# Two 64-column transfers moved from SyncE's queue to ScalarE's first instructions

## The chip, the cores and the metric

The kernel runs on one Trainium2 chip, on all 8 of its cores at once. Each core computes 256 of the 2048 output rows, and no core waits for another. The metric is device time in microseconds, that of the slowest core. Each core has five engines with a queue of instructions each: TensorE (PE in the rows), VectorE (DVE), ScalarE (ACT), GpSimd (POOL) and SyncE (SP). SyncE computes nothing here; it asks for transfers between device memory and the core's on-chip memory. ScalarE can ask for transfers too, in a queue of its own.

## The reference

A transformer block on `x` of 1 x 2048 x 1024 in float32: attention with one head of 256, and a gated feed-forward part.

```
x = x + layernorm(attn(layernorm(x)))      # qkv = n @ Wqkv + b; softmax(q k^T / 16) v; @ Wo + bo
x = x + layernorm(ffn(layernorm(x)))       # (silu(n @ W_gate^T) * (n @ W_up^T)) @ W_down^T
```

## The kernel before

Every float32 product is made of three products of halves: a tile is cast to a high half (mostly by ScalarE), the rest is its low half (mostly by VectorE), and TensorE adds high x high, high x low and low x high in one accumulator. Each core gets `x` with its own 256 rows first. The rows stand in 16 tiles of 128 rows; tiles 0 and 1 are the core's own.

The start, on which this change acts, runs as follows.

- **SyncE** asks for all loads in one fixed order (lines 321 to 334): own tile 0 in two halves of 512 columns, own tile 1 in two halves (line 323, `rows_raw<-x`, 256 KB each), `wq` in two halves of four chunks (line 325, `wq_raw<-wq`, 512 KB each), `wkt` in two halves (line 327, 512 KB each), a small bias, then row tiles 2 and 3 and the blocks `xt` of the transposed `x`. Each load adds 16 to a semaphore when all of it has landed. `own_loaded[t][h]` is that of half h of own tile t, `wq_loaded[h]` that of half h of `wq`.
- **VectorE** takes the statistics of own tile 0 (`x_stats_of`, lines 652 to 660, each half after its `own_loaded`), normalizes it (line 714) when GpSimd has the root (lines 383 and 385), then takes the statistics of own tile 1, and normalizes that.
- **TensorE** first makes 32 transposes of nothing (line 962), then transposes the two normalized tiles (line 955).
- **ScalarE** has in its queue, in this order: the high half of tile 0's transposes (line 433), the high half of `wq`'s first four chunks (`wq_half_high(0)`, line 437, after `wq_loaded[0]`), the high half of tile 1's transposes, and `wq_half_high(1)`; then the halves of `wkt` (lines 453 and 458) and of `q` (line 463). An instruction there does not start before the one ahead of it.
- TensorE's products for `q` (lines 983 and 988) start when the high halves of both tiles and of `wq`'s first half are there. Then it transposes row tile 2 (line 955) and multiplies `q` with `wkt` (lines 949 to 951). ScalarE casts `q` only behind the second half of `wkt`, whose mean VectorE takes when it has landed (lines 732 to 736).

After that TensorE computes scores, the weighted sum of the rows, the projections and the feed-forward part. The score loop takes `xt` from a ring of six buffers, and SyncE asks for the next piece when TensorE has used an old one.

Of the kernel before, what the change touches and what calls it, by code (L numbers as in the profile page):

```python
# [27 lines left out]
D = 256  # L28
# [5 lines left out]
BANK = 512  # L34
# [28 lines left out]
XT = PIECES * BLOCKS  # L63
POOL_PIECES = (5, 7, 9, 11, 13)
EARLY_ITEMS = 2
SHARED_ROWS = 8
FIRST_ROWS = (8, 4)

# [22 lines left out]
def transformer_block(nc, x, xt, wq, wkt, wv, wo, bqkv, bo, wffn, out):  # L91
# [5 lines left out]
    def at(name, kb, shape, dt=F32):  # L97
        return nc.alloc_sbuf_tensor_at(name, [P] + shape, dt, offset=base + int(kb * KB))
# [3 lines left out]
    rows_raw = at("rows_raw", 0, [TILES, C])  # L102
# [11 lines left out]
    wq_raw, wq_low = at("wq_raw", 64, [KC, D]), at("wq_low", 64, [KC, D], F32R)  # L114
# [84 lines left out]
    own_loaded = [[sem(f"own_loaded{t}_{h}") for h in range(HALF)] for t in range(QT)]  # L199
    x_loaded = {t: sem(f"x_loaded{t}") for t in range(QT, TILES)}  # L200
    wq_loaded = [sem(f"wq_loaded{h}") for h in range(HALF)]
# [42 lines left out]
    def cols(i, width=P):  # L244
        return slice(i * width, (i + 1) * width)

    def rows_high(t):
        return rows_high_a[:, t, :] if t < 8 else rows_high_b[:, t - 8, :]

    def piece(p):  # L250
        return slice(KP * p, KP * p + KP)

    def xt_split(part, g, columns):

        return xt_first[:, 2 * g:2 * g + 2, 1 - part, :, columns]

    def first_bank(t, g):

        return 2 * t + g if t < QT else 6 + g
# [19 lines left out]
    def wait_piece_used(engine, j):  # L279

        b, p = divmod(j, PIECES)
        if p == PIECES - 1:
            engine.wait_ge(s_ready, QT * (b + 1))
        else:
            engine.wait_ge(xt_used, (PIECES - 1) * b + p + 1)
# [6 lines left out]
    def wait_slot_free(engine, n):  # L292

        before = n - SLOTS
        if before < GU_ITEMS:
            c, which = before // 4, before % 4 // 2
            engine.wait_ge(gu_ready, 2 * group(c, QT - 1) + (1 + which if c < FULL else 2))
        else:
            engine.wait_ge(item_used, before - GU_ITEMS + 1)

    def item_cols(n):

        return 4 * 2 * REST if 4 * FULL <= n < GU_ITEMS else ITEM

    def rows_given_up(s):

        return 2 * s + 2 + (1 if 2 * s + 2 > SHARED_ROWS else 0)

    with nc.Block() as block:

        @block.sync
        def _(sp):
            def load_rows(t):
                sp.dma_start(rows_raw[:, t, :], x[cols(t), :]).then_inc(x_loaded[t], 16)

            def load_xt(j):
                if j >= RING:
                    wait_piece_used(sp, j - RING)
                sp.dma_start(xt_raw[j % RING][:], xt[j // PIECES, :, piece(j % PIECES), :]).then_inc(xt_loaded[j % RING], 16)

            for t in range(QT):
                for h in range(HALF):
                    sp.dma_start(rows_raw[:, t, cols(h, BANK)], x[cols(t), cols(h, BANK)]).then_inc(own_loaded[t][h], 16)  # L323
            for h in range(HALF):
                sp.dma_start(wq_raw[:, 4 * h:4 * h + 4, :], wq[:, 4 * h:4 * h + 4, :]).then_inc(wq_loaded[h], 16)
            for d in range(KD):
                sp.dma_start(wkt_raw[:, d, :], wkt[:, d, :]).then_inc(wkt_loaded[d], 16)
            sp.dma_start(bqkv_sb[:], bqkv[:, :, :]).then_inc(bqkv_loaded, 16)
            load_rows(2)
            load_rows(3)  # L330
            load_xt(4)
            load_xt(5)
            for t in range(4, 10):
                load_rows(t)
            for j in range(RING, XT):
                load_xt(j)
                if j - RING < 6:
                    load_rows(10 + j - RING)
            sp.wait_ge(s_ready, QT * BLOCKS)
            sp.dma_start(wv_raw[:, :, LOW, :], wv[:, :, :]).then_inc(wv_loaded, 16)  # L340
            sp.wait_ge(pt_ready, BLOCKS)
            sp.dma_start(bo_sb[:], bo[:, :]).then_inc(bo_loaded, 16)
            sp.dma_start(x_res[:], x[cols(0), :]).then_inc(res_loaded[0], 16)
            for n in range(ITEMS):
                if n == EARLY_ITEMS:
                    sp.wait_ge(pv0_done, 1)
                    sp.dma_start(wo_raw[:], wo[:, :, :]).then_inc(wo_loaded, 16)
                if n == SLOTS:
                    sp.wait_ge(nt_ready, HALF)
                    sp.dma_start(x_res[:], x[cols(1), :]).then_inc(res_loaded[1], 16)  # L350
                s = n % SLOTS
                if n < SLOTS:
                    sp.wait_ge(pv1_done, rows_given_up(s))
                else:
                    wait_slot_free(sp, n)
                if n < ITEMS - 1:
                    sp.dma_start(w_raw[s][:, 0:item_cols(n)], wffn[n, :, 0:item_cols(n)]).then_inc(item_loaded[s], 16)
                else:
                    sp.dma_start(w_raw[s][:, 0:C], wffn[n, :, 0:C]).then_inc(item_loaded[s], 16)
                    for rows in (slice(0, LAST_ROWS), slice(LAST_ROWS, P)):  # L360
                        sp.dma_start(w_raw[s][rows, C:2 * C], wffn[n, 0:LAST_ROWS, C:2 * C]).then_inc(item_loaded[s], 16)
            for q in range(QT):
                for h in range(HALF):
                    if q == QT - 1 and h == 0:
                        continue
                    sp.wait_ge(out_done if h == 0 else out_summed, q + 1)
                    sp.dma_start(out[cols(q), cols(h, BANK)], x1[q][:, cols(h, BANK)]).then_inc(out_stored, 16)
            sp.wait_ge(out_stored, 16 * QT * HALF)
# [54 lines left out]
        def _(act):  # L423
# [3 lines left out]
            def pieces_spread(bank):  # L427
                return ps[:, bank, :].rearrange("p (a k t) -> p a k t", a=2, k=2)

            def first_columns_high(i):  # L430
                for g in range(2):
                    act.wait_ge(first_ready, 2 * i + g + 1)
                    act.copy(xt_split(HIGH, g, cols(i)), pieces_spread(first_bank(i, g))).then_inc(first_high, 1)

            def wq_half_high(h):
                act.wait_ge(wq_loaded[h], 16)
                act.copy(wq_high[:, 4 * h:4 * h + 4, :], wq_raw[:, 4 * h:4 * h + 4, :]).then_inc(wq_highed, 1)

            def high_piece(j):
# [29 lines left out]
            def row_high(t):  # L469
# [5 lines left out]
                act.wait_ge(x_mean_negated, t + 1)  # L475
                act.activation(rows_high(t), rows_raw[:, t, :], ACT.Identity, bias=x_neg_mean[:, t:t + 1]).then_inc(rows_highed, 1)

            first_columns_high(0)
            wq_half_high(0)
            first_columns_high(1)  # L480
            wq_half_high(1)
            first_wkt_mean()
            for d in range(KD):
# [66 lines left out]
            def scale_output(q, h):  # L550
# [4 lines left out]
                else:  # L555
                    act.wait_ge(pv1_done, SHARED_ROWS + 1 if h == 0 else TILES + 1)
                act.activation(o_sb[q][:, cols(h, BANK)], ps[:, 4 + 2 * q + h, :], ACT.Copy, scale=inv_sum[:, q:q + 1]).then_inc(o_copied, 1)
# [19 lines left out]
            def item_high(n):  # L577
                s = n % SLOTS
                act.wait_ge(item_loaded[s], 16 * (n // SLOTS + (1 if n < ITEMS - 1 else 3)))
                act.copy(w_high[s][:, 0:item_cols(n)], w_raw[s][:, 0:item_cols(n)]).then_inc(w_highed, 1)  # L580
# [16 lines left out]

            for n in range(EARLY_ITEMS):
                item_high(n)
# [45 lines left out]
        def _(dve):  # L645
# [6 lines left out]
            def x_stats_of(t):  # L652
                if t >= QT:
                    dve.wait_ge(x_loaded[t], 16)
                for h in range(HALF):
                    if t < QT:
                        dve.wait_ge(own_loaded[t][h], 16)
                    dve.bn_stats(x_stats[:, t % (2 * TPB), h, :], rows_raw[:, t, cols(h, BANK)]).then_inc(x_stats_done, 1)  # L658
                dve.wait_ge(x_stats_done, HALF * (t + 1))
                dve.bn_aggr(x_moments[:, :, t], x_stats[:, t % (2 * TPB), :, :]).then_inc(x_moments_done, 1)  # L660
# [62 lines left out]
            x_stats_of(0)  # L723
            norm_own(0)
            x_stats_of(1)
            first_columns_low(0)
            norm_own(1)
# [139 lines left out]
            def item_low(n):  # L867
                s = n % SLOTS
                dve.wait_ge(w_highed, n + 1)
                low(w_low[s][:, 0:item_cols(n)], w_raw[s][:, 0:item_cols(n)], w_high[s][:, 0:item_cols(n)]).then_inc(w_lowed, 1)  # L870
# [22 lines left out]

            for n in range(EARLY_ITEMS):
                item_low(n)
# [421 lines left out]
```

## Time and profile before

| what | us |
| --- | --- |
| median of 3 runs | 332.34 (330.49 to 333.85) |
| profiled execution, its time | 334.13 |
| its span on the slowest core (core 2) | 332.3 |
| spans of the 8 cores | 327.4 to 332.3 |
| TensorE busy in that span | 316.7 (95%) |
| VectorE, ScalarE, GpSimd busy | 201.6, 145.5, 36.5 |

All rows are of one profiled execution, on core 2 where no core is named. Times run from the first instruction of a core. "span" is from its first to its last instruction. Where a row has a bracket, the number in it is the time that the engine sat idle ahead of that instruction, and behind the arrow stands what ended it. A row "SPq" is the asking for a transfer, not the transfer; "DMA" rows of the chain run from the asking to the landing.

### The profile page before, as it was taken

To read this page: it belongs to the slowest core of one execution; us is meant where nothing else is said; L and a number is where in the kernel's file an instruction comes from. 1 tells how busy PE (TensorE), PEld (TensorE's weight loads), DVE (VectorE), ACT (ScalarE), POOL (GpSimd) and SP (SyncE) were. 2 spreads that over 40 slices of the span, in tenths; PEclk is the share of its full clock that TensorE was granted. 3 is DMA by queue.
4 is the path that set the end of the run, shared out by engine and by line. 5 is a ranking of instruction groups with operands and counts; after the bars stand their busy time and mean duration, and the time that the engine had idled before them with its cause. 6 is when DMAs were issued, how large, how long until landed. Compare 5 with 4: busy or idle time off the path is not lost.

```text
span 332.3 us, 3775 instructions; the slowest of 8 cores (327.4 to 332.3 us)
## 1 busy us (share of the span) xinstructions
PE 316.7 (95%) x1524; PEld 264.0 (79%) x1524; DVE 201.6 (61%) x255; ACT 145.5 (44%) x160; POOL 36.5 (11%) x50
## 2 busy tenths in 40 slices
PE   8599999889999999999999999999999999999991
PEld 8499888668888878878788877888888988888881
DVE  3579797697899668579604587363561676522102
ACT  1757345746764452572214565451351572510001
POOL 2512145350000001003300000000000000001001
PEclk9899999999999999999999999999999999999997
DMA  6998999701634562950019990852824998500101
GB/s 142 291 305 272 233 264 272 247 2 44 209 106 149 177 203 94 282 195 0 0 51 319 304 336 3 321 183 74 282 88 158 291 289 259 144 0 2 64 0 63
DMA packets 12161, 55.82 MB, mean 168 GB/s; under 512 B 1392, under 2 KB 2416, under 8 KB 8176
## 3 DMA queue, kind: packets, MB, share of 16 engines
q1 hardware_dynamic: 12000, 55.32, 53.1%
q8 instruction: 12, 0.20, 0.2%
q10 hardware_dynamic: 144, 0.26, 0.2%
q14 instruction: 5, 0.04, 0.0%
HBM read 54.53 MB, written 1.05 MB: 167 GB/s over the span
## 4 chain that ended last, share of the span: by engine, by line
PE 78%; DMA 12%; ACT 4%; POOL 2%; DVE 1%; issue 1%; SPq 1%; DVEq 0%; ACTq 0%; POOLq 0%
PE ps L949 24%; PE ps L951 23%; PE ps L950 23%; DMA w_raw<-wffn 6%; DMA xt_raw<-xt 4%; PE ps L955 4%; DMA wq_raw<-wq 3%; PE ps L983 2%; ACT w_high L580 1%; POOL xt_low L290 1%; ACT xt_high L441 1%; PE ps L988 1%; PE ps L1104 1%; POOL scalars L385 1%; SPq L323 0%
## 5 line engine op out<-in xcount | busy, mean ns | idle before, releaser
L650 DVE TENSOR_TENSOR w_low<-w_raw,w_high 128x2048 fp32r<-128x2048 f32 (+1 forms) x33 | 74.2, 2254 | 28.5 <-ACT w_high L580 28.2
L580 ACT CAST w_high<-w_raw 128x2048 fp32r<-128x2048 f32 (+1 forms) x33 | 62.0, 1888 | 51.7 <-DMA w_raw<-wffn 51.7
L949 PE MATMUL ps<-w_high,n_t 128*128 128x512 f32 (+1 forms) x176 | 69.1, 393 | 0.2 <-DVE n_t L650 0.2
L951 PE MATMUL ps<-w_high,n_t 128*128 128x512 f32 (+1 forms) x176 | 67.8, 385 | 0.0
L950 PE MATMUL ps<-w_low,n_t 128*128 128x512 f32 (+1 forms) x176 | 67.7, 385 | 0.0
L949 PEld LDWEIGHTS ps<-w_high,n_t 128*128 128x128 f32 x176 | 33.1, 188 | 6.5 <-DVE n_t L650 0.6
L951 PEld LDWEIGHTS ps<-w_high,n_t 128*128 128x128 f32 x176 | 33.0, 188 | 6.5
L950 PEld LDWEIGHTS ps<-w_low,n_t 128*128 128x128 f32 x176 | 33.1, 188 | 5.9
L949 PE MATMUL ps<-w_high,h_t 128*128 128x512 f32 x84 | 32.9, 391 | 0.0
L951 PE MATMUL ps<-w_high,h_t 128*128 128x512 f32 x84 | 32.7, 389 | 0.0
L950 PE MATMUL ps<-w_low,h_t 128*128 128x512 f32 x84 | 32.7, 389 | 0.0
L390 POOL TENSOR_TENSOR scalars<-scalars 128x1 f32<-128x1 f32 x6 | 5.0, 834 | 246.8 <-DVE scalars L937 164.6
L950 PE MATMUL ps<-rows_low,probs_t 128*128 128x512 f32 x64 | 25.0, 390 | 0.0
L658 DVE BATCH_NORM_STATS2 scalars<-rows_raw 128x6 f32<-128x512 f32 x32 | 20.3, 674 | 4.8 <-DMA rows_raw<-x 4.8
L949 PE MATMUL ps<-xt_high,g_t 128*128 128x512 f32 x48 | 19.5, 406 | 2.1 <-POOL xt_low L290 1.6
L594 ACT CAST h_t<-ps 128x512 fp32r<-128x512 f32 x10 | 5.8, 582 | 29.7 <-PE ps L955 29.7
L951 PE MATMUL ps<-xt_high,g_t 128*128 128x512 f32 x48 | 18.8, 391 | 0.0
L950 PE MATMUL ps<-xt_low,g_t 128*128 128x512 f32 x48 | 18.7, 390 | 0.0
L935 DVE BATCH_NORM_STATS2 scalars<-ps 128x6 f32<-128x512 f32 x4 | 2.7, 694 | 26.3 <-PE ps L1250 26.3
L949 PEld LDWEIGHTS ps<-w_high,h_t 128*128 128x128 f32 x84 | 15.8, 188 | 3.2
L951 PEld LDWEIGHTS ps<-w_high,h_t 128*128 128x128 f32 x84 | 15.8, 188 | 3.2
L950 PEld LDWEIGHTS ps<-w_low,h_t 128*128 128x128 f32 x84 | 15.8, 188 | 3.2
(155 smaller groups left out, 496.0 us busy)
## 6 DMA issues: line engine op xcount, KB each, us to landing
w_raw<-wffn SPq DMA_DIRECT2D x30, 1024.0 KB, 8.4
rows_raw<-x SPq DMA_DIRECT2D x14, 512.0 KB, 12.9
xt_raw<-xt SPq DMA_DIRECT2D x12, 512.0 KB, 9.8
w_raw<-wffn SPq DMA_DIRECT2D x2, 768.0 KB, 5.9
rows_raw<-x SPq DMA_DIRECT2D x4, 256.0 KB, 4.7
wq_raw<-wq SPq DMA_DIRECT2D x2, 512.0 KB, 9.5
wkt_raw<-wkt SPq DMA_DIRECT2D x2, 512.0 KB, 12.0
wv_raw<-wv SPq DMA_DIRECT2D x1, 1024.0 KB, 6.1
```

The source lines that it names most:

```text
L290: engine.tensor_tensor(xt_low[i][:], xt_raw[i][:], xt_high[i][:].bitcast(F32), ALU.subtract).then_inc(xt_lowed[name], 1)
L385: pool.tensor_tensor(x_rstd[:, tiles], x_var_eps[:, tiles], minus_half[:, 0:n], ALU.pow).then_inc(x_rstd_done, n)
L390: pool.tensor_tensor(norm.var_eps[:], norm.moments[:, 1:2], eps[:, 0:1], ALU.add).then_inc(norm.eps_added, 1)
L580: act.copy(w_high[s][:, 0:item_cols(n)], w_raw[s][:, 0:item_cols(n)]).then_inc(w_highed, 1)
L594: act.copy(h_t[c][:, HIGH, :, cols(q)], spread(2 + gi % 2, 4)).then_inc(ht_high, 1)
L650: return dve.tensor_tensor(dst, src, high.bitcast(F32), ALU.subtract)
L658: dve.bn_stats(x_stats[:, t % (2 * TPB), h, :], rows_raw[:, t, cols(h, BANK)]).then_inc(x_stats_done, 1)
L949: pe.matmul(dst, stat(HIGH), mov(HIGH), start=first, stop=False)
L950: pe.matmul(dst, stat(HIGH), mov(LOW), start=False, stop=False)
L951: return pe.matmul(dst, stat(LOW), mov(HIGH), start=False, stop=last)
L955: last = pe.transpose(ps[:, bank, cols(j)], src[:, cols(first + j)], ident[:])
L983: pe.matmul(ps[:, 4 + d, 0:OWN], wq_high[:, k, cols(d)], xt_own(part, k), start=part == HIGH and k == 0, stop=False)
```

## The change

The first 64 columns of half 0 of own tile 1, and the first 64 columns of `wq`'s first chunk, are taken out of SyncE's transfers and asked for by ScalarE, as the first two instructions of its queue. Both are 128 runs of 256 bytes, 32 KB each. SyncE asks for the other 448 columns of that half, and for 960 of the 1024 columns of that half of `wq`, at the places in its order where the whole ones stood. The two semaphores now count to 32, so VectorE's statistics of own tile 1 wait for both parts, and so does ScalarE's cast of `wq`'s first half.

```diff
+LEAD = 64
 # SyncE
             for t in range(QT):
                 for h in range(HALF):
-                    sp.dma_start(rows_raw[:, t, cols(h, BANK)], x[cols(t), cols(h, BANK)]).then_inc(own_loaded[t][h], 16)
+                    here = slice(LEAD if t == 1 and h == 0 else h * BANK, (h + 1) * BANK)
+                    sp.dma_start(rows_raw[:, t, here], x[cols(t), here]).then_inc(own_loaded[t][h], 16)
             for h in range(HALF):
-                sp.dma_start(wq_raw[:, 4 * h:4 * h + 4, :], wq[:, 4 * h:4 * h + 4, :]).then_inc(wq_loaded[h], 16)
+                here = slice(LEAD if h == 0 else 4 * D, (4 * h + 4) * D)
+                sp.dma_start(wq_raw.rearrange("p k d -> p (k d)")[:, here], wq.rearrange("p k d -> p (k d)")[:, here]).then_inc(wq_loaded[h], 16)
 # ScalarE
             def wq_half_high(h):
-                act.wait_ge(wq_loaded[h], 16)
+                act.wait_ge(wq_loaded[h], 32 if h == 0 else 16)
...
+            act.dma_start(rows_raw[:, 1, 0:LEAD], x[cols(1), 0:LEAD]).then_inc(own_loaded[1][0], 16)
+            act.dma_start(wq_raw[:, 0, 0:LEAD], wq[:, 0, 0:LEAD]).then_inc(wq_loaded[0], 16)
             first_columns_high(0)
 # VectorE
-                        dve.wait_ge(own_loaded[t][h], 16)
+                        dve.wait_ge(own_loaded[t][h], 32 if t == 1 and h == 0 else 16)
```

At the head of SyncE's queue stood the four loads of the own tiles, the two of `wq` and the two of `wkt`:

```order
L311 UNCONDITIONAL_BRANCH
L323 DMA rows_raw<-x 128x512 x4
L325 DMA wq_raw<-wq 128x1024 x2
L327 DMA wkt_raw<-wkt 128x1024 x2
L328 DMA scalars<-bqkv 128x6
```

There now stands, in the changed kernel, whose line numbers are a few higher:

```order
L312 UNCONDITIONAL_BRANCH
L325 DMA rows_raw<-x 128x512 x2
L325 DMA rows_raw<-x 128x448
L325 DMA rows_raw<-x 128x512
L328 DMA wq_raw<-wq 128x960
L328 DMA wq_raw<-wq 128x1024
L330 DMA wkt_raw<-wkt 128x1024 x2
```

SyncE's transfers are as many as before and in the same order; the third and the fifth are narrower. At the head of ScalarE's queue stood the load of its function table (`ACT_TABLE_LOAD`) and the casts of the transposes and of `wq`:

```order
L422 UNCONDITIONAL_BRANCH
L433 ACT_TABLE_LOAD
L433 CAST xt_first<-ps 128x2x2x128 x2
L437 CAST wq_high<-wq_raw 128x1024
L433 CAST xt_first<-ps 128x2x2x128 x2
```

There now stands:

```order
L425 UNCONDITIONAL_BRANCH
L481 DMA rows_raw<-x 128x64
L482 DMA wq_raw<-wq 128x64
L436 ACT_TABLE_LOAD
L436 CAST xt_first<-ps 128x2x2x128 x2
L440 CAST wq_high<-wq_raw 128x1024
L436 CAST xt_first<-ps 128x2x2x128 x2
```

The two small transfers stand ahead of the table load, and nothing else has moved on ScalarE. The rows of the other engines are the same in both kernels.

## Rows read from the trace of the kernel before

**Rows 1.** Spans and granted clock of cores: core, us, mean granted TensorE clock.

```profile
core 2: 332.3 us, clock 0.988
core 4: 331.9 us, clock 0.994
```

**Rows 2.** Busy time by stretch: stretch, length, engines' busy us, PEclk, DMA share, GB/s.

```profile
22.20:332.30 310.10, 299.95 (x1420) 247.79 (x1419) 190.60 (x235) 135.59 (x147) 28.99 (x33) 0.99 0.51 163
```

**Rows 3.** Chain that ended last, in order of time: start, us, what.

```profile
0.72 0.38 SPq L323
...
2.57 9.16 DMA wq_raw<-wq
11.75 1.05 ACT wq_high L437
...
13.82 5.57 PE ps L983 x32
...
49.53 12.94 DMA xt_raw<-xt
```

**Rows 4.** Timeline of the start: start, us, engine line op, [idle before, releaser].

```profile
3.36 1.28 DVE L658 BATCH_NORM_STATS2 scalars<-rows_raw 128x6 f32<-128x512 f32 x2 [3.36 <-DMA rows_raw<-x]
...
8.34 1.07 ACT L433 CAST xt_first<-ps 128x512 fp32r<-128x512 f32 x2 [6.34 <-PE ps L955]
8.35 1.36 DVE L658 BATCH_NORM_STATS2 scalars<-rows_raw 128x6 f32<-128x512 f32 x2 [1.43 <-DMA rows_raw<-x]
...
11.61 1.11 PE L955 MATMUL ps<-ident,xn_own 128*128 128x128 f32 x8 [2.88 <-DVE xn_own L714]
```

**Rows 5.** Busy time by stretch, columns as in rows 2.

```profile
1.50:3.50 2.00, 1.99 (x10) 1.99 (x11) 0.14 (x1) 0.50 (x1) 0.00 (x0) 1.00 0.72 261
3.50:5.50 2.00, 2.00 (x11) 2.00 (x11) 1.36 (x3) 0.00 (x0) 0.38 (x2) 1.00 0.97 33
...
7.50:10.00 2.50, 1.24 (x12) 1.00 (x10) 1.62 (x4) 1.07 (x2) 0.00 (x0) 1.00 0.94 244
10.00:13.00 3.00, 1.11 (x8) 0.84 (x8) 2.02 (x4) 1.25 (x2) 1.27 (x5) 1.00 0.97 380
```

**Rows 6.** Transfers of the stretch from 2.0 to 3.5 us, all queues.

```profile
DMA packets 274, 0.50 MB, mean 335 GB/s; under 512 B 29, under 2 KB 29, under 8 KB 274
```

**Rows 7.** Line 323, its third transfer (half 0 of own tile 1): issue ns, landing us.

```profile
L323 SPq DMA_DIRECT2D rows_raw<-x x1: 424/424/424, 1.6 to 1.6; - x1
...
DMA to landing us min/median/max: 6.7/6.7/6.7
```

**Rows 8.** Line 642, ScalarE's only transfer before the change: issue ns, landing us.

```profile
L642 ACTq DMA_DIRECT2D out<-x x1: 376/376/376, 329.1 to 329.1; - x1
...
DMA to landing us min/median/max: 2.8/2.8/2.8
```

**Rows 9.** Chain that ended last on core 4, its start: start, us, what.

```profile
4.00 13.38 DMA wkt_raw<-wkt
```

**Rows 10.** Timeline of core 4: start, us, engine line op, [idle before, releaser].

```profile
8.10 0.69 DVE L658 BATCH_NORM_STATS2 scalars<-rows_raw 128x6 f32<-128x512 f32 x1
...
13.10 4.08 PE L983 MATMUL ps<-xt_first,wq_high 128*128 128x256 f32 x32 [0.71 <-ACT xt_first L433]
...
17.02 2.08 PE L988 MATMUL ps<-xt_first,wq_low 128*128 128x256 f32 x16
...
19.16 1.15 ACT L458 ACTIVATE wkt_high<-wkt_raw,wkt_neg_mean 128x1024 fp32r<-128x1024 f32 x1 [2.93 <-DVE wkt_neg_mean L736]
19.52 1.09 PE L955 MATMUL ps<-ident,rows_raw 128*128 128x128 f32 x8 [0.43 <-DMA rows_raw<-x]
...
21.24 0.39 PE L949 MATMUL ps<-q_t,wkt_high 128*128 128x256 f32 x1 [0.62 <-DVE q_t L743]
```

**Rows 11.** Busy time by stretch on core 2, columns as in rows 2.

```profile
14.00:16.00 2.00, 2.00 (x10) 2.00 (x11) 0.61 (x2) 1.97 (x4) 2.00 (x2) 0.50 0.96 189
```

## The prediction

> **What bounds the kernel now.** I read the page first, then the spans of the cores, the chain that ended last in order of time, the timeline of the first 22 us of core 2 (the slowest) and core 4 (the next), and a table of busy time by stretch. The cores that count are 2 and 4, with spans of 332.3 and 331.9 us [rows 1]. From 22.2 us on TensorE of core 2 is busy for 299.95 of 310.10 us [rows 2]: from there the kernel is bound by TensorE, and what the change can do is to let that stretch begin earlier or later. Transfers come back into the chain once, at 49.53 us, where a piece of `xt` takes 12.94 us to land [rows 3]. It is asked for when TensorE has used an old piece, so an earlier TensorE asks earlier; the shift is handed on as far as the transfers ahead of it in the queue are early too.
>
> The start is bound by arrivals, on the two cores in different ways. On core 2 the chain goes from the asking for `wq`'s first half at 2.57 us, 9.16 us until it lands at 11.73, a cast of 1.05, the casts of tile 1's transposes, and then the products for `q`, from 13.82 on [rows 3]. Own tile 1 is late too, as VectorE waits 1.43 us for it at 8.35 [rows 4], but that is not the end of the chain: TensorE transposes tile 1 from 11.61 on, for 1.11 us in two halves [rows 4], so the first half is there at about 12.2, and ScalarE is not through with `wq` before 11.75 + 1.05 = 12.80 [rows 3]. On core 4 the products for `q` are through at 17.02 + 2.08 = 19.10, and TensorE then waits 0.43 for row tile 2 and 0.62 for `q`; `q` is behind the second half of `wkt`, which lands at 4.00 + 13.38 = 17.38 [rows 9, 10]. On both cores it is the stream of transfers as a whole that is late.
>
> **Where the stream loses time.** The table by stretch shows a hole. From 2.0 to 3.5 us 335 GB/s arrive [rows 6], from 3.5 to 5.5 only 33, though the engines of the transfers are noted as busy for 0.97 of that time [rows 5]: few packets, each long under way. The hole stands at the third transfer in SyncE's queue, the first half of own tile 1. It lands 6.7 us after it was asked for [rows 7]; the first of tile 0 is asked for at 0.72 [rows 3] and lets VectorE start at 3.36, after 2.6 [rows 4]. At 335 GB/s the two microseconds would have carried 0.67 MB in place of 0.07, so the hole costs 2.0 x (1 - 33/335) = 1.8 us. A second, shallower place is the first half of `wq`, 244 GB/s from 7.5 to 10 us against 380 in the three microseconds behind it [rows 5]; it costs 2.5 x (1 - 244/380) = 0.9 us. These two places are the ones of which the change touches 64 columns ahead of time.
>
> **The change part by part.** *The two issues on ScalarE.* An issue there takes 376 ns [rows 8], so the table load starts 0.75 us later. ScalarE sits idle for 6.34 us ahead of its first cast [rows 4]; that covers it. Without this cover it would be 0.75. *The issues on SyncE* stay as many, and their costs the same. *The bytes* are the same, 64 KB of them on another queue. *The packets* are 256 more, for as many runs of 256 bytes. No row shows such runs by themselves. From below they cost their bytes, which SyncE no longer carries, so nothing; from above as much as the packets from 2.0 to 3.5 us: 274 of them in 1.5 us on 16 engines [rows 6] are 88 ns each, and 16 more on each engine would be 1.4 us. The packets of that stretch are nearly all of 2 KB, eight times the size, so I take a value near the lower end, 0.4 us (an estimate, about a quarter of the upper bound). *The waits for 32.* A transfer on ScalarE's queue landed after 2.8 us [rows 8], so the two parts, asked for from about 0.7 on, are in place at about 3.5 and 3.9 us, or 1.8 later if they meet the hole; VectorE wants tile 1 at 8.35 - 1.43 = 6.92 [rows 4], and the cast of `wq` comes later still. The added waits cost nothing.
>
> *The hole.* This is the term that decides. If the long first packets belong to the data, that is, if the first reading of a region is slow and a second one is not, the two small transfers pay for it from about 2 us on, beside tile 0, and SyncE's stream runs on through 3.5 us. The gain of the stream lies between 0 and 1.8 us for tile 1, and up to 0.9 more for `wq`. I take the whole 1.8 less the 0.4 for small packets, 1.4 us, and nothing for `wq`, whose slowness is spread over the transfer and does not stand at its first packets alone.
>
> What becomes of 1.4 us: on core 2 `wq` lands at 10.3, its cast ends at 11.4, tile 1's transposes (VectorE's 1.43 us of waiting gone) are there from 10.8 on, and the products start at 12.4 in place of 13.8. So span 332.3 - 1.4 = 330.9. On core 4 `wkt` lands 1.4 earlier, but TensorE is then the next to be late: VectorE had no wait ahead of tile 1 there (the row at 8.10 has no bracket [rows 10]), since tile 0 itself came late, so the products for `q` still end at 19.10, and with the transposes of row tile 2, 1.09, the next stage starts at about 20.2 in place of 21.24 [rows 10]. Core 4 gains some 1.05, to 330.85. The slowest core thus ends 1.4 earlier. The profiled execution took 334.13 us, 1.8 above its span and above the median of 332.34; 1.4 off either is 332.7 and 330.9, and I forecast for the median: 330.9 us.
>
> **The rivals.** *Nothing happens (332.3).* The hole may belong to the moment or to the place in SyncE's queue, not to the data. For this speaks that the stretch from 14 to 16 us is slow as well, at 189 GB/s [rows 11], in the second half of `wkt`, whose region the first half has been reading from by then. Against it speaks how sharp the hole is, and that it stands at the first transfer of a new tile. Then SyncE's third transfer, narrower by an eighth, waits just as long. The gain is 0, less 0.4 for small packets at the most: 332.3 to 332.7. A rule of the Trainium skill would make it this case: DMA: Bandwidth & Descriptors, section "Issuing engines are not separate DMA queues", says that transfers asked for by different engines run on the same 16 DMA engines and interleave, so that a second asking engine saves only the time to ask. By that rule the gain is nil, as SyncE asks just as often as before. The trace shows the rule's premise only in part, since in the start no second queue carries data.
>
> *The small transfers get in the way (333.7).* They are asked for at about 0.7, as early as SyncE's first [rows 3], and go through the same engines as tile 0. If their packets cost the upper bound of 1.4 us, or hold the engines while they wait for their own first reading, and the hole stays where it is, everything behind is later by up to 1.4. On core 2 tile 0 alone could be 1.43 late unnoticed, VectorE's wait would be shorter by it; what counts is the stream, `wq` on core 2 and `wkt` on core 4, which have no slack, so it decides as soon as the stream is late by more than the 0.4 above: 332.3 + 1.4 = 333.7. Against it speaks that the semaphore writes, the 29 packets under 512 bytes from 2.0 to 3.5 us, did not keep that stretch from 335 GB/s [rows 6]. DMA: Bandwidth & Descriptors, section "Rules for kernel authors", counts transfers under 64 KB as mostly overhead, which would speak for this rival; no row here shows one of that size by itself.
>
> *A higher clock as well (329.4).* On core 2 the clock was at half, 1.2 of 2.4 GHz, from 14 to 16 us [rows 11], behind waits of TensorE of which the longest was 2.88 us [rows 4], and the 32 products took 5.57 us; on core 4 they took 4.08 [rows 3, 10]. With less waiting core 2 may keep the full clock, for 1.5 us more. But then `wkt` or core 4 is the later, so the slowest core gains only a part; with a gain for `wq` too I put this at 3 us in all at the most, 329.4.
>
> **How the numbers follow.** Forecast 0.45 (its own range 330.3 to 331.6), nothing 0.32, slower 0.15, more by the clock 0.08. About 1%, 3.3 us, is what a measurement of this kernel can tell from no change: 329.0 or less, 335.7 or more. None of the four cases reaches that by its own sum; only the spread of the runs (330.5 to 333.9 before) takes them there, mostly the last case. So faster 0.06, same 0.90, slower 0.04. The range holds the forecast, nothing, most of the slower case and of the faster one: 329.5 to 333.6.
>
> **What the profile of the changed kernel would show.** If right: between 3.5 and 5.5 us well over 150 GB/s in place of 33; half 0 of tile 1 landed about 5 us after its asking or sooner, no wait of VectorE ahead of tile 1's statistics on core 2; `wq`'s first half landed at some 10.3 us, `wkt`'s second at some 16; the first product for `q` at 12.4. If nothing happens, the hole is at the same place with the same depth. If they are in the way, tile 0 lands later than 3.4 us and the hole is as long as before. The forecast is wrong if the hole moves to another transfer, `wq` above all, and the stream ends as late as before.

## The result, and the profile after

The change made the kernel slower. The median of 20 runs is 335.48 us (333.87 to 336.85) against 332.91 (330.49 to 335.63) of the kernel before in the same comparison: ratio 1.0075, 95% interval 1.0059 to 1.0092, some 2.5 us. That is outside the range, on the other side than forecast, and within the 1% of "no change". Some executions fall in a slower state of the chip, whatever the kernel, and the ratios and means here leave them out.

The spans of the cores, after (core, us, mean granted TensorE clock):

```profile
core 1: 330.0 us, clock 0.986
core 2: 328.3 us, clock 0.992
core 3: 331.3 us, clock 0.985
core 4: 327.5 us, clock 0.996
core 5: 332.3 us, clock 0.983
core 6: 326.4 us, clock 0.997
core 7: 333.6 us, clock 0.979
```

Cores 2 and 4, the slowest two of before [rows 1], have short spans now (328.3 and 327.5); cores 7, 5 and 3 are the slowest. That holds for these two executions: in the 20 of the changed kernel each of the eight cores is the slowest two or three times. The mean over all eight is nearly the same here, 329.95 before and 329.73 after, and the cores have come apart. That the mean stands still does not repeat: where both kernels ran side by side on one chip (`after_again` below, 15 executions of before and 6 of the changed kernel), it went from 328.94 to 330.68, and the slowest core from 330.91 to 333.67.

The chain that ended last, after, on core 7 (start, us, what):

```profile
0.72 4.63 DMA rows_raw<-x
5.38 1.30 DVE scalars L663 x2
...
8.93 1.20 DVE scalars L663 x2
...
11.52 2.95 DVE xn_own L719 x2
14.52 1.13 PE ps L960 x4
15.67 0.59 ACT xt_first L436
16.31 6.81 PE ps L988 x32
23.12 1.92 PE ps L993 x16
```

Before, it began with `wq`'s landing, and the products for `q` ran from 13.82 on for 5.57 us [rows 3]. Now it begins with own tile 0: the first half lands 4.63 us after its asking, at 5.35, where VectorE of core 2 began at 3.36 [rows 4]. From there VectorE is never idle for long, and the one piece that is out of proportion is the normalization of tile 1 at 11.52: two instructions, 2.95 us. The timeline of the same core shows what stands beside it (start, us, engine line op, [idle before, releaser]):

```profile
5.38 1.29 DVE L663 BATCH_NORM_STATS2 scalars<-rows_raw 128x6 f32<-128x512 f32 x2 [5.38 <-DMA rows_raw<-x]
...
7.93 1.00 DVE L719 TENSOR_SCALAR xn_own<-rows_raw,scalars 128x512 f32<-128x512 f32 x2 [1.02 <-POOL scalars L388]
...
11.44 3.02 DVE L719 TENSOR_SCALAR xn_own<-rows_raw,scalars 128x512 f32<-128x512 f32 x2
11.66 2.52 POOL L403 TENSOR_TENSOR wq_low<-wq_raw,wq_high 128x1024 fp32r<-128x1024 f32 x1
...
14.52 1.12 PE L960 MATMUL ps<-ident,xn_own 128*128 128x128 f32 x4 [1.55 <-DVE xn_own L719]
...
16.31 6.81 PE L988 MATMUL ps<-xt_first,wq_high 128*128 128x256 f32 x32 [0.67 <-ACT xt_first L436]
```

Tile 0's two halves are normalized in 1.00 us, tile 1's in 3.02. At 11.66, while the first half of tile 1 is in work, GpSimd begins its subtraction for the low half of `wq`'s first chunk (line 403); of the four instructions of line 719 on this core the shortest lasts 536 ns, the middle 543, and the longest, the second half of tile 1, 2570. TensorE waits 1.55 us for that last one, then begins `q` at 16.31. On core 4 the subtraction begins 0.81 us after the normalization, behind the start of its second half; the second half is no longer for it (540 ns), and the subtraction takes 2.41 us, for 2.37 on core 0:

```profile
10.79 0.99 DVE L719 TENSOR_SCALAR xn_own<-rows_raw,scalars 128x512 f32<-128x512 f32 x2
...
11.60 2.41 POOL L403 TENSOR_TENSOR wq_low<-wq_raw,wq_high 128x1024 fp32r<-128x1024 f32 x1 [0.56 <-ACT wq_high L440]
```

All cores, put together from their timelines and landings (us; "took" is the pair of line 719 for tile 1):

| core | tile 0 whole, before | after | tile 1 normalized after, from | took | subtraction from | first `q` product, before | after |
| --- | --- | --- | --- | --- | --- | --- | --- |
| 0 | 3.95 | 5.43 | 10.92 | 0.99 | 12.13 | 13.55 | 13.33 |
| 1 | 4.82 | 5.61 | 11.10 | 3.02 | 11.32 | 13.78 | 15.97 |
| 2 | 3.92 | 5.20 | 10.69 | 0.99 | 11.84 | 13.82 | 13.10 |
| 3 | 4.60 | 6.40 | 11.89 | 3.03 | 12.12 | 13.46 | 16.76 |
| 4 | 4.78 | 5.29 | 10.79 | 0.99 | 11.60 | 13.10 | 13.19 |
| 5 | 4.20 | 6.31 | 11.80 | 3.02 | 12.02 | 13.01 | 16.67 |
| 6 | 4.76 | 4.84 | 10.33 | 1.00 | 11.88 | 13.04 | 12.82 |
| 7 | 3.99 | 5.95 | 11.44 | 3.02 | 11.66 | 12.97 | 16.31 |

Three things are to be seen. Tile 0 is later on every core, 5.63 in the mean for 4.38. In three of the four pairs of neighbours (0 and 1, 2 and 3, and so on) one core is 1.0 to 1.2 us later than the other; before, that was 0.6 to 0.9 in all four. And on the four cores where the subtraction begins within 0.5 us of the normalization, the two meet (VectorE's second half waits), and `q` begins about 3 us later than on the other four. Their spans are 330.0 to 333.6 us, those of the other four 326.4 to 328.4. Before the change they met nowhere: the subtraction began 0.6 to 1.9 us too late for that.

Now the stream of transfers. Busy time by stretch, columns as in [rows 2], on core 7 of after, and then on core 2 of after:

```profile
2.00:3.50 1.50, 1.50 (x9) 1.50 (x9) 0.00 (x0) 0.93 (x1) 0.00 (x0) 1.00 0.57 107
3.50:5.50 2.00, 2.00 (x11) 2.00 (x11) 0.12 (x1) 0.00 (x0) 0.00 (x0) 1.00 1.05 238
```

```profile
2.00:3.50 1.50, 1.50 (x9) 1.50 (x9) 0.00 (x0) 0.93 (x1) 0.00 (x0) 1.00 0.53 186
3.50:5.50 2.00, 2.00 (x11) 2.00 (x11) 0.95 (x2) 0.00 (x0) 0.00 (x0) 1.00 1.17 204
```

The 33 GB/s of 3.5 to 5.5 us [rows 5] are gone on core 2, but so are the 335 from 2.0 to 3.5 [rows 6]. By the same view of all eight cores the means are 291 GB/s from 2.0 to 3.5 and 118 from 3.5 to 5.5 before, 162 and 231 after. That is, from 2.0 to 5.5 us, 0.67 MB before and 0.71 after, some 30 KB more, 0.1 us's worth at 335 GB/s. The low rate has moved from tile 1, which can wait, into tile 0. The transfers of core 7 from 2.0 to 3.5 us by queue (packets, MB, share of 16 engines; q1 is SyncE's, q10 ScalarE's), after:

```profile
DMA packets 114, 0.16 MB, mean 107 GB/s; under 512 B 41, under 2 KB 41, under 8 KB 114
...
q1 hardware_dynamic: 73, 0.15, 54.1%
q10 hardware_dynamic: 41, 0.01, 2.8%
```

The small packets take 0.028 x 1.5 x 16 / 41 = 16 ns each of an engine. SyncE's take 0.541 x 1.5 x 16 / 73 = 178 ns, where they took 80 on this core before (264 packets, 87.7%). So it is not the small packets' own time; on this core tile 0's packets are longer under way beside them. So they are on cores 3 and 5, which have tile 0 latest (179 and 223 ns). On the other five cores SyncE's packets take 81 to 85 ns, as before the change (78 to 93 there); but in the same stretch only 127 to 157 of them run, for 196 to 274 before, and both queues together keep the engines busy for 51 to 65% of the time, for 72 to 89% before. What holds them back there, the rows don't show. SyncE's queue on core 2 of after, from 2.0 to 3.5 us:

```profile
q1 hardware_dynamic: 133, 0.25, 44.7%
```

Part of the loss may be paid back. Busy time from 55 to 70 us, before on core 2 and after on core 7:

```profile
55.00:70.00 15.00, 12.94 (x59) 9.88 (x58) 12.16 (x21) 9.38 (x11) 8.22 (x6) 1.00 0.60 181
```

```profile
55.00:70.00 15.00, 14.97 (x71) 12.05 (x70) 14.83 (x23) 9.29 (x12) 6.96 (x5) 1.00 0.54 191
```

TensorE stood for 2.06 us behind the late `xt` before [rows 3]; the later core finds its pieces there, 0.03. On the four cores where the two engines meet it is 0.02 us in the mean, for 1.16 on the same cores before. In that trace `q`'s 3 us are thus not all in the end; in `after_again` the four such cores still stand for 0.81 us in the mean, so this is a reading of one execution.

### The profile page after: what moved, and what is told of

Its sections match the earlier page's. It is cut to its first block, busy times and chain, and to the rows that moved or that the text cites. A ratio compares the mean times of both kernels' runs of the same rounds, so it can differ in the third digit from the quotient of the medians.

```text
span 333.6 us, 3777 instructions; the slowest of 8 cores (326.4 to 333.6 us)
## 1 busy us (share of the span) xinstructions
PE 317.9 (95%) x1524; PEld 264.9 (79%) x1524; DVE 207.2 (62%) x255; ACT 145.6 (44%) x160; POOL 36.4 (11%) x50
## 3 DMA queue, kind: packets, MB, share of 16 engines
HBM read 54.53 MB, written 1.05 MB: 167 GB/s over the span
## 4 chain that ended last, share of the span: by engine, by line
PE 79%; DVE 12%; DMA 4%; issue 2%; ACT 1%; POOL 1%; DVEq 0%; POOLq 0%; ACTq 0%
PE ps L954 24%; PE ps L956 23%; PE ps L955 23%; DVE scalars L663 5%; PE ps L960 4%; DMA wo_raw<-wo 2%; PE ps L988 2%; DVE xt_low L291 2%; DMA rows_raw<-x 1%; DVE xn_own L719 1%; DVE rows_low L675 1%; DVE scalars L665 1%; POOL scalars L388 1%; DVE wo_low L655 1%; DVE probs L684 1%
```

## The experiments

The theory after the result: the small transfers make tile 0 late; on the later cores VectorE's normalization of tile 1 then meets GpSimd's subtraction, and that is the loss. Rivals: tile 0's lateness itself is the loss; the packets (their number, their size) are; or the leads of `wq` are. ("Leads" are the two small transfers.) The diffs show the lines that matter; other lines that only follow from them, such as the counts of waits, are left out.

**Is it the meeting?** `after_hold` makes GpSimd begin its subtractions when VectorE has normalized both tiles, `before_hold` does the same in the kernel before.

```diff
+            pool.wait_ge(own_normed, HALF * QT)
             for h in range(HALF):
                 half = slice(4 * h, 4 * h + 4)
                 pool.wait_ge(wq_highed, h + 1)
```

> The changed kernel, and GpSimd's two subtractions for wq's low half held back until VectorE has normalized own tile 1. Theory 'meeting' (the loss comes from VectorE's second half of that normalization standing behind GpSimd's 2.4 us subtraction on some cores): no half above 0.6 us, the products for q start at 13.5 us or before on all 8 cores, time 331 to 332.5, not above the kernel before. Theory 'arrival' (the loss is that tile 0 lands later by itself): the hold changes nothing, 335.5.

> The kernel before with the same hold. Theory 'meeting': in the profile of before no core had the two meet, so nearly nothing changes, 332 to 333, at most its slowest executions go. Theory 'arrival': 332.9, nothing.

Measured: 0.9983 (0.9963 to 1.0004) for `after_hold`, 0.9996 (0.9974 to 1.0018) for `before_hold`. Tile 0 is as late as in after (4.67 and 5.42 us for its halves), the pair takes 1.0 us on all cores, and `q` begins at 12.9 to 15.0. The hold alone is worth nothing; with the change it takes the loss away here. `after_again` (the changed kernel) and `after_hold_again` are the same two once more, on one chip:

> The changed kernel again, beside the next one on the same chip. Ratio to before 1.006 to 1.009, with the normalization of own tile 1 taking 3.0 us on three cores or more.

> The changed kernel with GpSimd's subtractions held until VectorE has normalized own tile 1. Theory 'meeting': 0.996 to 1.001, 1.0 us for the normalization on all cores, so that nearly all of the loss is the meeting. If the later tile 0 were the larger part, 1.003 and more.

Measured: 1.0093 (1.0063 to 1.0123) and 1.0034 (1.0009 to 1.0060). The hold takes back 1.0093 / 1.0034 = 0.6% here, 1.0075 / 0.9983 = 0.9% in the first comparisons, 2 to 3 us. Between nothing and 1 us stays: 1.0034 lies above what was expected if nearly all of the loss were the meeting, and at the mark set for the other case, while `after_hold` and the two held runs further down show no loss. In `after_again` the two meet on cores 0, 2, 5 and 7, with spans of 331.1 to 334.1 us, for 328.0 to 330.4 on the other four. Core 2 of `after_hold_again` has tile 0 whole only at 6.62, later than any core of after, and yet the pair takes 0.99 us and `q` begins at 14.53:

```profile
12.12 0.99 DVE L720 TENSOR_SCALAR xn_own<-rows_raw,scalars 128x512 f32<-128x512 f32 x2
...
13.20 4.71 POOL L404 TENSOR_TENSOR wq_low<-wq_raw,wq_high 128x1024 fp32r<-128x1024 f32 x2 [0.83 <-DVE xn_own L720]
...
14.53 1.86 PE L989 MATMUL ps<-xt_first,wq_high 128*128 128x256 f32 x7 [0.71 <-ACT xt_first L437]
```

The other way round, `before_overlap` makes the two meet in the kernel before, where tile 0 is on time: VectorE waits for ScalarE's `wq` half ahead of normalizing tile 1, so that it and GpSimd start together. `before_overlap_hold` has the same wait and GpSimd held as above, so it shows what the wait costs by itself.

```diff
             first_columns_low(0)
+            dve.wait_ge(wq_highed, 1)
             norm_own(1)
```

> The kernel before, with VectorE waiting for the cast of wq's first half ahead of its normalization of own tile 1, so that this always runs beside GpSimd's first subtraction. Theory 'meeting': the second half of the normalization ends only with the subtraction, on all 8 cores, both halves together 3 us in place of 1.0; the products for q start 2.9 us later than before and more (the wait itself costs 0.3 to 0.9), at 16 to 17 us; ratio 1.008 to 1.012. Otherwise 1.0 us, and only the wait: 1.000 to 1.003.

> The same wait of VectorE, but GpSimd's subtractions held back until the normalization is through: the control for the wait. Theory 'meeting': 1.0 us for both halves, the products start 0.3 to 0.9 us later than before, at some 14 us; ratio 1.000 to 1.004.

Measured: 1.0118 (1.0074 to 1.0162) and 1.0040 (1.0017 to 1.0064). The meeting by itself costs 1.0118 / 1.0040 = 0.8%, 2.6 us. On every core of `before_overlap` the pair takes 3.12 or 3.13 us; here it is the first half that waits, for 2.67 us in all, though the profile shows it 0.05 us ahead of the subtraction. Core 2:

```profile
12.33 3.13 DVE L714 TENSOR_SCALAR xn_own<-rows_raw,scalars 128x512 f32<-128x512 f32 x2 [1.26 <-ACT wq_high L437]
12.38 2.34 POOL L400 TENSOR_TENSOR wq_low<-wq_raw,wq_high 128x1024 fp32r<-128x1024 f32 x1 [1.15 <-ACT wq_high L437]
```

**Which of the two small transfers?** `lead_tile` keeps that of tile 1 alone, `lead_wq` that of `wq` alone, each with the other's load as before; `lead_tile_hold` is `lead_tile` with GpSimd held.

> Only the lead of own tile 1 on ScalarE's queue; wq as before. Half the small packets. Theory 'meeting': tile 0 lands some 0.5 us later in place of 1 and more, the two meet on fewer cores, 333.5 to 335. Theory 'arrival': half of the loss, 334.2.

> Only the lead of wq's first chunk; own tile 1 as before. Theory 'meeting': wq is not earlier, as its slowness is not in its first packets, tile 0 some 0.5 us later, tile 1 lands as late as before; the two meet on some cores, 333 to 335. Theory 'arrival': half of the loss, 334.2.

> The lead of own tile 1 alone, on ScalarE's queue, with GpSimd's subtractions held until VectorE has normalized own tile 1: the candidate for a version below both kernels. Theory 'meeting': without it the lead of the tile costs only tile 0's delay, which is taken from the wait for tile 1; ratio 0.995 to 1.000. Theory 'arrival': as with the lead of the tile alone, 1.003 to 1.005.

Measured: 1.0037 (1.0008 to 1.0067), 1.0015 (0.9989 to 1.0041) and 0.9992 (0.9975 to 1.0010). Either makes tile 0 late, whole at 5.45 and 5.23 in the mean, and in each VectorE is held up on one core in the profiled execution. `lead_wq` doesn't even bring `wq`: it lands at 11.05, as before. Both together measured slower than either, though the interval of `lead_tile` reaches into that of the change; with GpSimd held nothing is left of `lead_tile`'s loss.

**Is it the small packets?** `few_packets` asks on ScalarE's queue for 16 whole rows in place of 64 columns of all rows, in runs of 2 KB and 4 KB, an eighth as many. They are the same 32 KB of tile 1, but 64 KB of `wq` in place of 32; SyncE asks for the other 112 rows.

```diff
-            act.dma_start(rows_raw[:, 1, 0:LEAD], x[cols(1), 0:LEAD]).then_inc(own_loaded[1][0], 16)
-            act.dma_start(wq_raw[:, 0, 0:LEAD], wq[:, 0, 0:LEAD]).then_inc(wq_loaded[0], 16)
+            act.dma_start(rows_raw[0:16, 1, cols(0, BANK)], x[P:P + 16, cols(0, BANK)]).then_inc(own_loaded[1][0], 16)
+            act.dma_start(wq_raw[0:16, 0:4, :], wq[0:16, 0:4, :]).then_inc(wq_loaded[0], 16)
```

> The leads are 16 whole rows in place of 64 columns of 128 rows: 16 runs of 2 KB of own tile 1 and 16 runs of 4 KB of wq, still ScalarE's first instructions; SyncE asks for the other 112 rows. An eighth of the packets of the change. Theory 'small packets' (each 256-byte packet takes about as long out of tile 0's stretch as a 2 KB one): tile 0's halves land at 3.8 and 4.5 us in the mean of the cores, as before, normalization and subtraction meet on no core, time as before, 332 to 334 (ratio 0.997 to 1.002). Rival 'first reading' (what delays tile 0 is the reading of another region, whatever the size of its packets): tile 0 lands 0.8 us later as in the changed kernel, ratio 1.004 to 1.008.

Measured: 1.0068 (1.0046 to 1.0090), as slow as after; tile 0 whole at 6.74 in the mean, the meeting on six cores. So the number of packets is not the cause. Whether tile 0 is later here than in after (5.63) for the larger packets or for the 32 KB more, no run separates.

**Is it the other reading beside tile 0?** `touch_same` and `touch_other` are the kernel before and one transfer more, 64 columns into a buffer that is filled later anyway: of own tile 1, or of row tile 12 (`cols(12)` in the line below). Nothing is taken out of SyncE's loads, and nothing reads what it brings; ScalarE waits for it ahead of the buffer's first use, long after the start.

```diff
+            act.dma_start(silu_sb[:, 0:64], x[cols(1), 0:64]).then_inc(lead_loaded, 16)
             first_columns_high(0)
```

> The kernel before, all its transfers as they were, and one more: ScalarE's first instruction asks for the 64 columns of own tile 1 a second time, into a place that nothing reads (a wait before the first silu, long after, is the only one for it). Theory 'first reading helps the region': half 0 of own tile 1 lands at 7.0 to 7.4 us in the mean of the cores (7.8 to 8.0 before), tile 0 0.8 later; ratio 1.001 to 1.005. Theory 'second queue only gets in the way': tile 0 later by 0.6 to 1.0 as with the real lead, tile 1 at 7.8 or later; ratio 1.001 to 1.006.

> The same with 64 columns of row tile 12, which is read 40 us later. Theory 'first reading helps the region': tile 0 0.8 later, but half 0 of own tile 1 lands as late as before or later still, 8.0 to 8.8. Theory 'second queue only gets in the way': the same landings as in the run that reads tile 1, within 0.2 us.

Measured: 1.0047 (1.0022 to 1.0071) and 1.0123 (1.0089 to 1.0157). One 32 KB reading on a second queue makes tile 0 late, whole at 5.43 and 5.93 in the mean, on the late cores at 6.1 to 6.3 and at 7.2 to 7.4. The loss needs no splitting of SyncE's loads, and it matters which rows are read, as nothing else differs between the two; why, stays open. Core 1 of `touch_same` adds a point: tile 0 is there at 4.77, as in before, but `wq` at 9.2, and the two meet all the same, since the subtraction is early.

**Can the leads wait for tile 0?** `late_leads` asks for them when tile 0 has landed.

```diff
+            act.wait_ge(own_loaded[0][1], 16)
             act.dma_start(rows_raw[:, 1, 0:LEAD], x[cols(1), 0:LEAD]).then_inc(own_loaded[1][0], 16)
```

> The changed kernel with ScalarE waiting for own tile 0 to land before it asks for the two leads. Both theories of tile 0's delay: tile 0 lands at 3.8 and 4.4 us as before; tile 1 and wq wait for their leads, which land at 7 to 8 us among the others, so tile 1 is not earlier than before; no meeting on most cores; ratio 0.998 to 1.003. If the loss did not come by way of tile 0's landing, it stays at 1.0075.

Measured: 1.0140 (1.0102 to 1.0177), a miss for both expected ratios. Tile 0 is on time again, as expected (whole at 4.50), but on core 2 the leads, asked for at 4.0 and 4.4, take this long to land:

```profile
L482 ACTq DMA_DIRECT2D rows_raw<-x x1: 384/384/384, 4.0 to 4.0; - x1
...
DMA to landing us min/median/max: 8.7/8.7/8.7
```

```profile
L483 ACTq DMA_DIRECT2D wq_raw<-wq x1: 1294/1294/1294, 4.4 to 4.4; - x1
...
DMA to landing us min/median/max: 10.4/10.4/10.4
```

VectorE has tile 1's statistics only from 12.75 on, behind 5.74 us of waiting, and `q` begins at 19.2 in the mean. No packet of ScalarE's queue runs on core 2 before 9.6 us. What SyncE asked for is not late.

**What is the hole?** `sp_head` asks for both leads at the head of SyncE's own queue, ahead of tile 0, and for nothing on ScalarE's. `whole_tiles` loads each own tile in one transfer of 512 KB, `quarters` loads tile 0 in four; `whole_tiles_hold` is the former with GpSimd held.

```diff
 # sp_head, on SyncE (ScalarE's two issues are taken out)
+            sp.dma_start(rows_raw[:, 1, 0:LEAD], x[cols(1), 0:LEAD]).then_inc(own_loaded[1][0], 16)
+            sp.dma_start(wq_raw[:, 0, 0:LEAD], wq[:, 0, 0:LEAD]).then_inc(wq_loaded[0], 16)
             for t in range(QT):
 # whole_tiles
-                for h in range(HALF):
-                    sp.dma_start(rows_raw[:, t, cols(h, BANK)], x[cols(t), cols(h, BANK)]).then_inc(own_loaded[t][h], 16)
+                sp.dma_start(rows_raw[:, t, :], x[cols(t), :]).then_inc(own_loaded[t][0], 16)
 # quarters
                 for h in range(HALF):
-                    sp.dma_start(rows_raw[:, t, cols(h, BANK)], x[cols(t), cols(h, BANK)]).then_inc(own_loaded[t][h], 16)
+                    for e in range(2 - t):
+                        here = slice(h * BANK + e * (BANK // (2 - t)), h * BANK + (e + 1) * (BANK // (2 - t)))
+                        sp.dma_start(rows_raw[:, t, here], x[cols(t), here]).then_inc(own_loaded[t][h], 16)
```

> The two leads at the head of SyncE's queue, none on ScalarE's. Theory 'taking turns' (tile 0 is late since each packet of the second queue is let in between two of SyncE's): in one queue the leads cost their own time, tile 0's halves land some 0.9 us later for the two issues ahead of them, 4.8 and 5.4, no more than in the changed kernel; if the first reading of tile 1's region is then paid ahead of tile 0, 5.5 us and more, and half 0 of tile 1 at 6.5 to 7. Ratio 1.002 to 1.010.

> The kernel before with each own tile asked for as one transfer of 512 KB in place of two of 256: own tile 1 is the second transfer of SyncE's queue, wq's first half the third. Theory 'place in the queue' (the third transfer stands in the hole): own tile 1 lands at 5 to 6 us, wq's first half as late as before or later, 11 to 12. Theory 'region' (the first reading of own tile 1 is slow): own tile 1 lands at some 8 us as before. Time: 0.996 to 1.006, as wq and wkt bound the start.

> The same with GpSimd's subtractions held until VectorE has normalized own tile 1. Landings as in the run without the hold, under either theory. Time 0.995 to 1.003; below the run without the hold only if normalization and subtraction meet there on some core.

> The kernel before with own tile 0 asked for as four transfers of 256 columns: own tile 1 starts with the fifth transfer of SyncE's queue. Theory 'place in the queue': the hole stands at tile 0's third quarter, so the second half of tile 0 lands 2 to 3 us later than its first half, at 6 us and more; own tile 1 is then only some 0.5 us behind each half. Theory 'region': both halves of tile 0 land by 5 us, own tile 1 at 8 us or later.

Measured: `sp_head` 1.0141 (1.0111 to 1.0171), `whole_tiles` 1.0050 (1.0029 to 1.0071), `whole_tiles_hold` 0.9992 (0.9972 to 1.0012), `quarters` 334.49 us in its only execution, beside a median of 334.09 before. `whole_tiles` shows the meeting without any second queue: tile 0, now one transfer, is whole at 5.06 in the mean, the two engines meet on four cores, and with GpSimd held the loss is gone, with tile 0 as late (5.01). Busy time by stretch on core 2 of `sp_head`:

```profile
2.00:3.00 1.00, 1.00 (x6) 1.00 (x6) 0.00 (x0) 0.01 (x1) 0.00 (x0) 1.00 0.21 48
3.00:4.00 1.00, 1.00 (x7) 1.00 (x6) 0.00 (x0) 0.00 (x0) 0.00 (x0) 1.00 1.13 16
4.00:5.00 1.00, 1.00 (x7) 1.00 (x6) 0.00 (x0) 0.00 (x0) 0.00 (x0) 1.00 0.07 8
5.00:6.00 1.00, 1.00 (x6) 1.00 (x6) 0.00 (x0) 0.00 (x0) 0.00 (x0) 1.00 0.88 147
```

The leads land at 2.5 and 3.6, and then the hole stands ahead of tile 0, whose halves land at 7.35 and 8.10 in the mean; the two engines meet on all cores. In `quarters` the third transfer is a part of tile 0, and the four land without a hole, at 3.28, 3.88, 4.35 and 5.12 in the mean; the low rate stands at 4.5 to 5.5 us, 72 GB/s in the mean of the cores, and tile 1's first half lands at 8.13 in the mean (7.81 before). In `whole_tiles` tile 1 is the second transfer, and the low rate stands at 4.5 to 5.5 too, 131 GB/s, less deep. That it belongs to the third transfer is refuted by these two; that it belongs to the first reading of tile 1 alone, by `sp_head`, where tile 1 and `wq` have been read from and tile 0 waits. What the hole hangs on stays open.

## Why the prediction was wrong

**The bound: right.** From 23.1 us on TensorE of core 7 is busy for 302.31 of 310.50 us, and the start decides through when `q` begins. But the cores that count were taken to stay 2 and 4; in the profiled execution they are 7, 5 and 3, and in others again different ones.

**The issues: right.** ScalarE's table load is later, and ScalarE still sits idle for 6.29 us ahead of its first cast on core 7. SyncE asks as before.

**The small packets, 0.4 us: about right as packets, wrong as a term.** At 16 ns, 16 more on each engine are 0.26 us; the upper bound of 88 ns each is out. What was missing is that a second reading beside tile 0 slows tile 0's own stream, by longer packets on three cores (178 ns for 80 on core 7) and by fewer of them on the other five, and that it is tile 0 that pays: 0.90 us on its first half and 1.25 on its second in the mean of the cores. The row that the argument against the third case rested on, that semaphore writes do no harm [rows 6], is no row of a second reading, and does not bear on it.

**The hole, 1.8 us: the step that failed first.** The leads were to pay for the hole beside tile 0 for nothing; tile 0 paid 1.25 us for them, and on four cores VectorE's normalization of tile 1, later by 0.4 to 1.8 us, ran into GpSimd's subtraction. The 1.8 us were also sized on core 2, where the hole is deepest; on core 4, with 151 GB/s from 3.5 to 5.5 us, the same sum gives 1.1. The rate from 3.5 to 5.5 us rose as the sign asked (204 and 238 GB/s, for "well over 150"), and still the stream had gained only some 30 KB by then: the rate rose because it had fallen ahead of it. Tile 1's first half lands 0.5 us earlier in the mean (7.31 for 7.81), `wq`'s first half 0.56 (10.48 for 11.04), `wkt`'s second half 1.4 (15.69 for 17.05). So in this trace what the stream was to gain did come at its end, and is of no use to the late cores. Little of it repeats. In the four traces with the changed loads (after, `after_again`, `after_hold`, `after_hold_again`) `wkt`'s second half lands at 15.69 to 17.02 in the mean of the cores, in the four with the loads of before (before, `before_hold`, `before_overlap`, `before_overlap_hold`) at 16.75 to 17.09: 0.6 us earlier, not 1.4. `wq`'s first half gains 0.4 and tile 1's 0.2, and tile 0 is 1.1 later (5.53 for 4.45). A sign that only looks at the hole can't tell the forecast from the rival; that tile 0 would land later could, and it was named.

**The waits: "cost nothing" held here.** On cores 2 and 7 the parts landed 4.0 to 5.0 us after the asking, not 2.8 [rows 8], still ahead of their use. `late_leads` shows that this hung on asking early.

**What was not in the sum.** The prediction followed tile 0, tile 1 and `wq` each by itself, up to the first product, and wrote that on core 2 tile 0 alone could be 1.43 us late unnoticed. It did not list what GpSimd does while VectorE normalizes tile 1. On core 2 before, `wq`'s cast ends at 12.80 [rows 3], and the normalization stands at 11.02 to 12.02; on core 7 before, 0.6 us were left. A later tile 0 and an earlier `wq` both use this up. The forecast itself, with `wq` 1.4 earlier, would have run into it on cores where tile 1 does not gain as much, as core 1 of `touch_same` shows. The Trainium skill, SBUF — State Buffer, section "Who interferes with whom", says that VectorE's `tensor_scalar` can use the two ports that it shares with GpSimd, and that whoever issues first holds them for its whole instruction. The trace agrees, with 2570 ns for 543 when GpSimd was first, and no loss on core 4 when VectorE was 0.36 us ahead. That it is these ports on which the two meet is taken from the page; the runs show the waiting, and that it goes when GpSimd is held.

**The rivals.** "They get in the way" (333.7, at 0.15) had the direction right, and named tile 0 later than 3.4 us as its mark. Its mechanism was the packets or the stream as a whole, which is not what happened: the stream's end is not later. It lacked the meeting, 2 to 3 us. "A higher clock as well" turned round on core 7: behind waits of TensorE of 2.38 and 1.55 us the granted clock is at half, 1.2 of 2.4 GHz, from 14 to 22 us, and the 32 products take 6.81 us, for 5.57 and 4.08 before [rows 3, 10]. "Nothing happens" (332.3) had the gain right and missed the loss. The rule of the Trainium skill that stood beside it (DMA: Bandwidth & Descriptors, section "Issuing engines are not separate DMA queues") gave no gain, and the trace agrees so far: by 5.5 us the stream is no further.

**What stays open.** Of the loss, whether the 0 to 1 us beside the meeting is tile 0's lateness; why a second reading slows tile 0's, and on some cores by longer packets and on others by fewer; and what the hole hangs on.

## What to carry to other kernels

A load asked for earlier on a second queue took its time here from the load that is first in use, 1 us and more for 32 KB: look which tile is needed first, and what it loses, before counting what a later one gains. When arrivals move by a microsecond, list what VectorE and GpSimd do at the new times, since 1.0 us of work became 3.0 by a start 0.2 us apart. And with the slowest of eight cores as the metric, read all eight, and more than one execution: the slowest core was another from one to the next, so the two cores that a single profile names are no basis for a sum.

## What the runs showed of the hardware

- VectorE's 512-wide `tensor_scalar` stood behind a running subtraction of GpSimd for 2.0 us (543 to 2570 ns); who is first decides, within some 0.1 us. Shown 0.11 us ahead (core 6 of `touch_same`), VectorE's half took 541 ns and the subtraction 2.65 us for 2.37; shown 0.03 and 0.05 us ahead (core 7 of `whole_tiles`, all cores of `before_overlap`), VectorE's half still waited, 2.66 and 2.67 us.
- Loads of a second queue, asked for when SyncE had just asked for the last of its first 3 MB (`late_leads`, core 2), landed after 8.7 and 10.4 us, at 12.7 and 14.9, where SyncE's `wq` second half landed at 12.2 and `wkt`'s first at 14.7: as if behind all that was asked for earlier. The Trainium skill, DMA: Bandwidth & Descriptors, section "Queues, rings and completion order", says that an engine takes turns between its queues by packets. By that, as an estimate, 32 KB, eight runs of 256 bytes on each engine, would need a few turns; the measurement differs, as no packet of that queue ran before 9.6 us, 5.6 after the asking.
- Of two neighbouring cores one has tile 0 later at the start, by 1.0 to 2.2 us in `after_again` and `after_hold_again` on each of the four pairs; in the pair of 4 and 5 it is another one in the second run.
- 32 KB read beside tile 0 cost it 1.05 us in the mean when they were of tile 1, and 1.55 when of row tile 12 (one profiled execution of each).
